# Causal attention: four products on four column groups issued together, and the maxima's rows sent from GpSimd

## The edit

The four products of a batch are no longer interleaved with the keyed products of that batch. They are issued one after the other in the next step, behind the first score, once all four exponentials of the batch are done; one semaphore count stands for the four. ScalarE copies their result one group later (ahead of the second exponential in place of the first). The three DMAs of the maxima's parts are issued by GpSimd directly behind the subtraction that makes the third part; before, ScalarE issued them behind its third exponential.

```diff
--- before.py
+++ after.py
@@ -858,13 +858,15 @@
                           q_a[0:ROWS, r % RING_A, HG * g:HG * (g + 1), :].rearrange("p j s -> p (j s)"),
                           start=False, stop=True).then_inc(a_keyed, 1)
 
-            def attend_a(b, r, g):
-
-                pe.wait_ge(a_exp, G * b + g + 1)
-                if g == 0 and there(b - 1):
+            def attend_a(b, r):
+
+                pe.wait_ge(a_exp, G * b + G)
+                if there(b - 1):
                     pe.wait_ge(a_copied, b)
-                pe.matmul(ps[32 * g:32 * g + 32, PV, :], v_a[:, r % RING_A, g, :], probs_a[:, g, :],
-                          start=True, stop=True).then_inc(a_pv, 1)
+                for g in range(G):
+                    mm = pe.matmul(ps[32 * g:32 * g + 32, PV, :], v_a[:, r % RING_A, g, :], probs_a[:, g, :],
+                                   start=True, stop=True)
+                mm.then_inc(a_pv, 1)
 
             def turn_y_a(b):
                 pe.wait_ge(a_copied, b + 1)
@@ -879,22 +881,20 @@
             def step(b, r):
                 if there(b + 1):
                     turn_max_a(b + 1, r + 1)
-                if there(b - 1):
-                    attend_a(b - 1, r - 1, G - 1)
                 if there(b + 2):
                     pe.wait_ge(a_op_in[(r + 2) % RING_A], 7 * 16 * (lap_a(b + 2, r + 2) + 1))
                 for g in range(G):
                     if there(b + 2):
                         score_a(b + 2, r + 2, g)
+                    if there(b - 1) and g == 0:
+                        attend_a(b - 1, r - 1)
                     if there(b):
                         keyed_a(b, r, g)
-                        if g >= 1:
-                            attend_a(b, r, g - 1)
                     if there(b - 1) and g == 2:
                         turn_y_a(b - 1)
 
             causal_steps(pe, step)
-            attend_a(B - 1, B - 1, G - 1)
+            attend_a(B - 1, B - 1)
             turn_y_a(B - 1)
 
 
@@ -1207,24 +1207,19 @@
                         if there(b - 1):
                             act.wait_ge(a_max_in[k], 48 * lap_of(b + 1, r + 1, 2))
                         act.activation(max_split_a[:, k, 0, :], ps[0:H, 7, 0:S], ACT.Copy).then_inc(a_max_first, 1)
-                    if there(b - 1) and g == 0:
+                    if there(b - 1) and g == 1:
                         copy_pv(b - 1)
                     if there(b):
                         act.wait_ge(a_keyed, G * b + g + 1)
-                        if there(b - 1):
-                            act.wait_ge(a_pv, G * b + g - 3)
+                        if there(b - 1) and g == 0:
+                            act.wait_ge(a_pv, b)
                         act.activation(probs_a[:, g, :], ps[:, 2 + g % 2, :], ACT.Exp).then_inc(a_exp, 1)
                     if there(b + 1) and g == 0:
                         act.wait_ge(a_max_rest, b + 2)
                         act.activation(max_split_a[:, k, 1, :], max_rest_a[:, k, :], ACT.Copy).then_inc(a_max_second, 1)
-                    if there(b + 1) and g == 2:
-                        act.wait_ge(a_max_third, b + 2)
-                        for p in range(PARTS):
-                            act.dma_start(q_a[ROW_MAX + p:ROW_MAX + p + 1, (r + 1) % RING_A, :, :],
-                                          max_split_a[:, k, p, :]).then_inc(a_max_in[k], 16)
 
             def copy_pv(b):
-                act.wait_ge(a_pv, G * b + G)
+                act.wait_ge(a_pv, b + 1)
                 if there(b - 1):
                     act.wait_ge(a_y, b)
                 act.activation(pv_a[:, :], ps[:, 6, :], ACT.Copy).then_inc(a_copied, 1)
@@ -1787,6 +1782,11 @@
                 if there(b + 1):
                     pool.wait_ge(a_max_second, b + 2)
                     pool.tensor_tensor(max_split_a[:, (r + 1) % 2, 2, :], max_rest_a[:, (r + 1) % 2, :], max_split_a[:, (r + 1) % 2, 1, :], ALU.subtract).then_inc(a_max_third, 1)
+                    pool.wait_ge(a_max_third, b + 2)
+                    pool.sem_inc(go, 1)
+                    for p in range(PARTS):
+                        pool.dma_start(q_a[ROW_MAX + p:ROW_MAX + p + 1, (r + 1) % RING_A, :, :],
+                                       max_split_a[:, (r + 1) % 2, p, :]).then_inc(a_max_in[(r + 1) % 2], 16)
                 if there(b - 1):
                     add_input(b - 1, r - 1)
```

## What the kernel has to compute

```python
def _L0_attn_ref(x, Wq, bq, Wk, bk, Wv, bv):
    q = jnp.einsum('bse,hed->bhsd', x, Wq) + bq[None, :, None, :]
    kg = jnp.einsum('bse,ged->bgsd', x, Wk) + bk[None, :, None, :]
    vg = jnp.einsum('bse,ged->bgsd', x, Wv) + bv[None, :, None, :]
    k = jnp.repeat(kg, per, axis=1)
    v = jnp.repeat(vg, per, axis=1)
    scores = jnp.einsum('bhqd,bhkd->bhqk', q, k) * (1.0 / np.sqrt(d))
    causal = jnp.triu(jnp.ones((s, s), dtype=bool), k=1)
    scores = jnp.where(causal[None, None, :, :], -jnp.inf, scores)
    attn = jax.nn.softmax(scores, axis=-1)
    out = jnp.einsum('bhqk,bhkd->bhqd', attn, v)
    return out.transpose(0, 2, 1, 3).reshape(x.shape[0], s, h * d)
```

## Where the time went without the edit

| what | value |
|---|---|
| time, median of 3 runs | 1367.6 us (1365.34 to 1372.39) |
| span of the profiled execution | 1358.7 us |
| TensorE busy in the whole span | 845.5 us, 62% |
| VectorE, ScalarE, GpSimd busy | 706.7, 466.7, 389.4 us |
| window 500 to 550 us: TensorE busy, granted clock, DMA share | 49.45 us, 1.00, 0.72 |
| window 550 to 600 us: TensorE busy, granted clock, DMA share | 49.12 us, 1.00, 0.62 |
| products with the values (L866), first and last start | 476.6 and 605.8 us |

### Its profile

One profiled execution on the slowest core, in us unless ns is written; L12 is line 12 of the kernel. 1 busy time (PEld: TensorE's weight loads), 2 busy tenths in 40 slices (PEclk: granted clock), 3 DMA queues, 4 the chain that ended last, 5 costly groups with the idle time before them and its releaser, 6 DMA issues.

```text
span 1358.7 us, 20839 instructions
## 1 busy us (share of the span) xinstructions
PE 845.5 (62%) x5172; PEld 534.5 (39%) x5188; DVE 706.7 (52%) x1636; ACT 466.7 (34%) x1004; POOL 389.4 (29%) x394
## 2 busy tenths in 40 slices
PE   2448888887872299985777773213877878870000
PEld 1124555444531133322655562112666767750000
DVE  5366666665624244424566545798443444436343
ACT  2315666565631034432242320000555555540000
POOL 7500000000034111110111110001655555537775
PEclk7759999999996699995999987555888998885555
DMA  3655544445245747741221210000555555673443
GB/s 107 198 69 58 59 53 51 50 49 55 30 145 200 174 110 157 163 117 45 69 64 54 85 32 31 0 0 12 151 156 156 158 166 146 147 132 112 139 136 112
DMA packets 150597, 134.06 MB, mean 99 GB/s; under 512 B 58016, under 2 KB 136384, under 8 KB 150048
## 3 DMA queue, kind: packets, MB, share of 16 engines
q1 hardware_dynamic: 136784, 99.97, 32.4%
q0 software_dynamic: 12240, 33.44, 10.8%
q10 hardware_dynamic: 1536, 0.20, 0.1%
HBM read 92.95 MB, written 40.00 MB: 98 GB/s over the span
## 4 chain that ended last, share of the span: by engine, by line
PE 35%; issue 29%; DVE 13%; DMA 9%; POOL 6%; SPq 4%; ACT 2%; DVEq 1%; POOLq 0%; ACTq 0%
PE ps L1091 6%; PE ps L1103 5%; PE ps L866 4%; DMA step_region<-y_rows,step_region 3%; PE ps L1097 3%; DMA weights_region<-in_x 3%; DVE step_region L1672 3%; PE ps L996 2%; POOL step_region L1840 1%; DVE step_region L1631 1%; DVE step_region L1630 1%; PE ps L835 1%; PE ps L857 1%; PE ps L837 1%; SPq L475 1%
## 5 line engine op out<-in xcount | busy, mean ns | idle before, releaser
L1819 POOL DMA_INDIRECT step_region<-x_d,step_region x159 | 151.4, 952 | 235.0 <-DVE step_region L1642 180.6
L1347 DVE TENSOR_REDUCE weights_region<-ps 128x2 f32<-128x512 f32 x256 | 162.9, 683 | 57.6 <-PE ps L700 57.1
L1652 DVE COPY step_region<-ps 128x256 f32<-128x256 f32 x159 | 67.5, 425 | 156.4 <-PE ps L1097 153.6
L1091 PE MATMUL ps<-step_region 128*128 128x128 f32 x636 | 114.3, 308 | 52.7 <-issue 49.5
L1150 ACT ACTIVATE weights_region<-ps 128x1024 f32<-128x1024 f32 x128 | 129.0, 1023 | 38.0 <-PE ps L740 36.7
L1091 PEld LDWEIGHTS ps<-step_region 128*128 128x128 f32 x636 | 102.7, 216 | 81.8 <-issue 64.9
L700 PE MATMUL ps<-weights_region 96*128 96x256 bf16 x512 | 93.3, 293 | 63.8 <-DMA weights_region<-in_x 48.9
L1103 PE MATMUL ps<-weights_region,step_region 128*128 x318 | 109.7, 430 | 0.2 <-DVE step_region L1659 0.2
L1840 POOL DMA_INDIRECT step_region<-y_rows,step_region x96 | 96.5, 1005 | 41.7 <-issue 25.3
L1292 ACT ACTIVATE step_region<-weights_region 128x256 f32 x159 | 65.2, 410 | 122.0 <-DVE step_region L1624 74.9
L1747 POOL TENSOR_TENSOR weights_region<-weights_region 8x256 bf16<-8x256 f32 x32 | 20.0, 626 | 286.2 <-ACT weights_region L1136 286.2
(11 more groups left out here) (215 smaller groups left out, 1512.3 us busy)
## 6 DMA issues: line engine op xcount, KB each, us to landing
y_rows<-step_region SPq DMA_DIRECT2D x159, 128.0 KB
weights_region<-in_w SPq DMA_DIRECT2D x4, 2048.0 KB, 8.1
weights_region<-in_w SPq DMA_DIRECT2D x16, 512.0 KB, 4.0
step_region<-x_d SPq DMA_DIRECT2D x16, 256.0 KB, 3.5
step_region<-in_cond SPq DMA_DIRECT2D x16, 256.0 KB, 4.1
q_parts<-weights_region SPq DMA_DIRECT2D x24, 128.0 KB, 2.5
k_parts<-weights_region SPq DMA_DIRECT2D x24, 128.0 KB, 2.3
weights_region<-q_parts SPq DMA_DIRECT2D x16, 192.0 KB
```

What stands on the lines that cost most here:

```text
L1091: mm = pe.matmul(ps[:, HIDDEN + r % 2, 0:128], w1_now[:, r % 2, c * 128:(c + 1) * 128], x_turned[:, r % 2, c, :], start=c == 0, stop=c == ...
L1347: dve.tensor_reduce(neg_max[:, r % RING, :, h], ps[:, h % 2, :].rearrange("p (c t) -> p c t", c=KC), AX.X, ALU.max, negate=True).then_inc( ...
L1819: pool.indirect_dma_start(x_rows[:, r % AHEAD, :], None, x2_d, bass.IndirectOffsetOnAxis(ap=tile_token[:, r % AHEAD:r % AHEAD + 1], axis=0 ...
```

## Forecast, written ahead of the run

The maxima's row transfers were to bound the kernel: their loop summed to 7.2 us against TensorE's 5.3, with about 6.7 us a batch taken, saving 26 us to 1342 us, range 1320 to 1362, faster with chance 0.83.

## Timing with the edit

The edit cost 0.91% of the run time.

The changed kernel took 1378.0 us (median of 7 runs, 1374.73 to 1382.22), beside 1365.72 us (7 runs) of the kernel before on the same chip: a ratio of 1.0091, 95% interval 1.0058 to 1.0124. It is slower by 0.9%, where 1342 us and a faster kernel had been forecast. The profiled execution has a span of 1375.8 us, 17.1 us above the one of before.

A forecast was written before the change was run, and what follows sets the result against it.

The forecast's parts named there:

- TensorE was the limit: Around the change, 500 to 600 us: TensorE busy 98.6 of 100 us at granted clock 1.00, 8.3 us a batch.
- the products shrink to about 1.15 us a batch: On TensorE, a batch's products with the values go from 4.2 to about 1.15 us, issued to four column groups.
- TensorE's work in a step at a granted clock of 1.00: TensorE's work per batch was to fall from 8.3 to 5.3 us, saving 49 us at most over the stage.
- The maxima's rows set the next pace: Between batches, the row transfers' loop of 7.2 us exceeds TensorE's 5.3 us, gaining 1.1 us a batch, 18 us over 16.
- a pace of 6.7 us a batch: Pace taken for the stage's batches, between the row loop's 7.2 us and TensorE's 5.3 us; 26 us gained in all.
- The loop through the maxima's rows: Keyed product 0.38, exponential 0.60, copy 0.29, GpSimd's subtraction 0.42, three issues 3.0, landing 2.5; sum 7.2 us.
- three issues of 1.0 us: On GpSimd, the maxima's row DMAs priced by the indirect issue's row, 3.0 us together as a bound.
- a landing of 2.5 us: Landing of the maxima's rows, taken from the 2.5 us measured when ScalarE issued them.
- the strongest rival in the prediction: GpSimd's issues and landing take 8 us instead of 5.5, loop 9.7 us, 22 us lost, 1390 us; slower 0.10.

## Looking back

### Why the prediction was wrong

**The main cause of the measured outcome.** The change put the four products of a batch behind the first score on TensorE's queue. That score waits for the operand loads of a later batch, and SyncE starts loads only when ScalarE has copied the products of an earlier one. So copy, seven load issues, landing, score, products, keyed product, exponential and the next copy became one loop that each step (the work on one batch) has to go round. It took 9.20 us in its shortest round and 10.42 on average over eleven (in the other ten TensorE's granted clock was lower), above the 8.43 us in which a TensorE that was hardly ever idle finished a steady step before. TensorE's busy time fell from 98.6 to 67.2 us in 100 us, but the batches in them from 12 to 10, and 28.0 us of the idle time ended with the last load. The proof is the reordering alone: with the products ahead of the wait for the loads and the copy ahead of the first exponential, the same work took 1344.16 us instead of 1378.0 (ratios to the kernel before of 0.9828 and 1.0091), and 6.96 us a step on average over the stage instead of 9.47 (8.21 before the change).

**TensorE was the limit, and the products shrink to about 1.15 us a batch: right.** At full clock the eight matmuls of a batch to four column groups take 1.07 us together, where the two of one group took 1.05 us before. The Trainium skill, TensorEngine Tiling (Array Packing), section Key Properties, says that different tiles can execute their loads and matmuls in parallel; the trace agrees. TensorE's work in a step at a granted clock of 1.00 fell to 5.5 us, where 5.3 had been forecast.

**The maxima's rows set the next pace: this is the step that failed.** The prediction took the larger of TensorE's work and one loop, from keyed product through the DMAs of the maxima's rows to the next keyed product, with a pace of 6.7 us a batch, and took that for all that could bind. It left out what else the moved products wait for and who waits for them, so the loop through the loads, 9.20 us at its shortest, stood in the sum at nothing. The loop through the loads could have been read ahead of time from the diff and the trace before: the wait for the loads stands above the new place of the products, SyncE's loads stand behind the copy, and the issues alone run from 543.09 to 547.22 in the trace of before.

**The loop through the maxima's rows was also mis-sized.** The prediction added three issues of 1.0 us, after indirect ones, and a landing of 2.5 us. GpSimd's direct issues took 0.50 us each (497 ns), and landing 3.0 to 3.3 us. Landing counts from the start of an issue, so only two issues stand ahead of the last row's landing. With 0.60 us from the subtraction to the first issue, which the sum left out, that makes 4.6 to 4.9 us, not 5.5. With only the DMAs moved to GpSimd the kernel took 1368.43 us, a ratio of 0.9995: the strongest rival in the prediction, GpSimd's transfers being too slow, didn't happen, though the kernel got slower, by another way. The Trainium skill, Trainium Kernel Development and Optimization, section Key Constraints, says that issuing from several engines only saves the sequencer's issue time. The run fits this and shows no more: the issue time that was taken off ScalarE wasn't the limit, and the time didn't move.

**The clock made it worse.** TensorE now sat idle for about 2 us and more in each step. Over 100 us its granted clock was 0.81 on average, part of the time at the 1.2 GHz level, in place of 1.00, the 2.4 GHz level throughout. The 512-column matmuls that start a score took 479 ns on average in place of 384, and the work inside the loop, from the score that waited to the exponential, took 3.91 us in a round of 11.53 us beside 2.19 in the round of 9.20. With idle time filled by matmuls that nothing reads, the granted clock was 0.98, a round at full clock 9.28 us, and the kernel took 1374.46 us: more work, and no slower, but still 0.5% above the kernel before. How much of the loss in time the clock makes stays open, as the intervals of the two ratios, 1.0091 and 1.0046, overlap.

**Where the forecast of 1342 us would have held.** With products and copy put ahead of those waits the step was 6.96 us and the time 1344.16 us, beside 6.7 and 1342 forecast. The nearness is chance and doesn't confirm the loop through the maxima's rows: in that kernel the first matmuls of a score still wait 8.7 us in 80 for the loads, while TensorE's waits for the maxima's rows come to 0.8 us, and the core's DMA engines are busy for 0.86 of the time. What sets its pace was not tested.

### What to carry to other kernels

When work is moved on an engine that runs in order, list what stands ahead of it in its new place, what those waits hang on, and who waits for the moved work; close every such loop and add it up, not only the one that the change is about. Work that frees a buffer belongs ahead of the wait for the load that refills a later one, on each engine that it passes: moving the products alone gave 1359.7 us, products and copy together 1344.16 us, where the changed kernel took 1378.0. Work taken off the busiest engine pays only down to the longest of these loops: TensorE's work in a step fell to 5.5 us, and the loop through the loads took 9.20.

### What the hardware showed that I had not expected

GpSimd's plain DMA issues cost half of its indirect ones (0.50 us beside 1.0 us). Their rows landed 0.4 us later than ScalarE's with the rest of the kernel unchanged (3.0 beside 2.6 us, 500 to 580 us), but with the products moved they took 3.3 us from either engine, so the landing goes with the rest of the kernel more than with the issuing engine. In the kernel with the idle time filled, one step fell to a granted clock of 0.85 after a wait of 2.16 us for the loads, while the other steady steps, one with a wait of 2.01 us among them, stayed at 1.00.
